# Projecting each query and key once and fetching the rotation partner by a transfer between rows of SBUF

**Trace summary.** One profiled execution on the slowest core, in us unless ns is written; L12 is line 12 of the kernel. 1 busy time (PEld: TensorE's weight loads), 2 busy tenths in 40 slices (PEclk: granted clock), 3 DMA queues, 4 the chain that ended last, 5 costly groups with the idle time before them and its releaser, 6 DMA issues.

```text
span 704.8 us, 14391 instructions
## 1 busy us (share of the span) xinstructions
PE 573.2 (81%) x5064; PEld 449.8 (64%) x5064; DVE 357.3 (51%) x806; ACT 273.7 (39%) x742; POOL 294.0 (42%) x365
## 2 busy tenths in 40 slices
PE   3987989999567757799999999998849449999990
PEld 3875777898345544566666566666528439999980
DVE  5545454465342354454765476636554714445613
ACT  2324454443134222354444444444422124544430
POOL 6176200530361554553656365635420673025035
PEclk9988999999789876899999999999977769999996
DMA  8432333331000000000000000000000123223212
GB/s 332 164 112 83 117 103 109 101 90 43 12 12 4 17 8 8 9 1 1 2 2 1 2 1 3 1 2 1 3 0 1 43 82 91 61 73 104 64 64 71
DMA packets 36356, 35.23 MB, mean 50 GB/s; under 512 B 5888, under 2 KB 29568, under 8 KB 35904
## 3 DMA queue, kind: packets, MB, share of 16 engines
q1 hardware_dynamic: 32192, 25.91, 12.0%
q0 software_dynamic: 4096, 8.40, 3.8%
HBM read 19.99 MB, written 14.29 MB: 49 GB/s over the span
## 4 chain that ended last, share of the span: by engine, by line
PE 68%; DVE 12%; issue 7%; POOL 6%; DMA 4%; ACT 2%; POOLq 0%; SPq 0%; DVEq 0%; ACTq 0%
PE O L324 11%; PE A L230 11%; PE A L232 8%; PE A L231 8%; PE O L280 3%; DMA yg<-returned,slot_i 3%; DVE o_lo L722 3%; PE T L317 3%; PE S L368 3%; PE Y L317 3%; PE Y L230 2%; PE O L404 2%; POOL sent L1025 2%; POOL yg L1042 2%; DVE area_t L722 2%
## 5 line engine op out<-in xcount | busy, mean ns | idle before, releaser
L722 DVE TENSOR_TENSOR area_t<-A,tables 128x512 f32<-128x512 f32 x128 | 87.4, 688 | 100.9 <-PE A L232 100.3
L1042 POOL DMA_INDIRECT yg<-returned,slot_i x64 | 61.4, 960 | 147.2 <-DMA returned<-yb 117.4
L636 ACT ACTIVATE probs<-S,neg_max 128x80 f32<-128x80 f32 x256 | 59.5, 344 | 107.6 <-DVE neg_max L870 107.6
L324 PE MATMUL O<-w,area_q 128*128 x736 | 97.6, 276 | 1.4 <-ACT yb L607 1.2
L324 PEld LDWEIGHTS O<-w,area_q 128*128 128x128 f32 x736 | 89.5, 192 | 2.2 <-issue 2.1
L230 PE MATMUL A<-xt_hi,wa_hi 128*128 128x512 f32 x128 | 63.7, 498 | 28.9 <-DVE area_t L722 22.2
L1025 POOL DMA_INDIRECT sent<-x_hat,slot_i x64 | 62.7, 979 | 55.9 <-DVE slot_i L808 37.3
L1060 POOL TENSOR_TENSOR k_rot<-area_t 128x512 f32<-128x512 f32 x32 | 41.2, 1288 | 87.1 <-DVE area_t L722 87.1
L601 ACT ACTIVATE area_p<-A 128x512 f32<-128x512 f32 x92 | 55.0, 598 | 43.8 <-PE A L232 43.8
L1058 POOL TENSOR_TENSOR area_q<-area_t 128x512 f32<-128x512 f32 x32 | 40.9, 1278 | 67.1 <-DVE area_t L722 67.1
L232 PE MATMUL A<-xt_hi,wa_lo 128*128 128x512 f32 x128 | 54.2, 424 | 0.0
(11 more groups left out here) (141 smaller groups left out, 1208.5 us busy)
## 6 DMA issues: line engine op xcount, KB each, us to landing
xb<-sent SPq DMA_DIRECT2D x92, 64.0 KB, 2.0
returned<-yb SPq DMA_DIRECT2D x92, 64.0 KB
area_v<-wa_in SPq DMA_DIRECT2D x12, 256.0 KB, 2.9
area_v<-w_in SPq DMA_DIRECT2D x9, 256.0 KB, 4.7
sent<-area_v SPq DMA_DIRECT2D x2, 1024.0 KB, 10.5
w<-w_in SPq DMA_DIRECT2D x1, 2048.0 KB, 12.2
x<-x_in SPq DMA_DIRECT2D x4, 256.0 KB, 4.3
sent<-x_hat,slot_i POOLq DMA_INDIRECT x64, 2.2
```

The lines of the kernel that those rows point to most:

```text
L324: ins = nc.tensor.matmul(out[:, 0, 0:P], h_turned[:, n % 2, j * P:(j + 1) * P], w2[:, bass.ds(offsets[n] + j * P, P)], start=j == 0, stop= ...
L636: ins = nc.scalar.activation(probs[:, u % 2, slot, p, :], psum["S"][:, slot, p * KW:(p + 1) * KW], ACT.Exp, bias=neg_max[:, u % 2, slot, p ...
L722: return nc.vector.tensor_tensor(out, a, b, op)
L1042: nc.gpsimd.indirect_dma_start(out=yg[:, r % RING, c, :], out_offset=None, in_=returned[h], in_offset=bass.IndirectOffsetOnAxis(ap=slot_i[ ...
```

**Timings so far.**

| | before |
|---|---|
| time, median of 3 executions | 710.86 us (707.59 to 712.96) |
| the profiled execution's own time | 706.63 us |
| its span in the profile | 704.8 us |
| busy share of PE, DVE, ACT, POOL | 81%, 51%, 39%, 42% |
| granted clock, mean of the span | 0.916 |
| attention, first part (183 to 275 us) | PE busy 62.61 of 92 us, granted clock 0.81 |
| attention, next part (275 to 320 us) | PE busy 38.03 of 45 us, granted clock 0.89 |
| attention, settled (320 to 480 us) | PE busy 147.31 of 160 us, granted clock 1.00 |
| end of attention and what follows (480 to 540 us) | PE busy 44.25 of 60 us, granted clock 0.83 |
| one gather on GpSimd | 0.96 us, 64 in the whole kernel |

**Computes.**

```
x = x + 0.5 * ffn(layernorm(x))
x = x + attn(layernorm(x))
x = x + 0.5 * ffn(layernorm(x))

attn: x = x * rsqrt(mean(x*x) + eps) * g_norm
      q, k, v = split(x @ W_qkv)                  # 16 heads of 64 channels
      q = q * cos + rotate_half(q) * sin          # rotate_half: (t0, t1) -> (-t1, t0) for each
      k = k * cos + rotate_half(k) * sin          #   pair of neighbouring channels
      q, k, v -> segments of 64 tokens; k, v get 16 learned rows in front
      out = softmax(mask(q k^T / 8)) v
      return out @ W_out
ffn:  shared expert + sum of the top 2 of 8 experts, weighted by a softmax of their gates
```

**Modification.** The weights of queries and keys keep the channels in their own order, each unit has one projection of queries and one of keys, and the attention weights shrink from twelve blocks of 512 columns to eight (`QK_COLS` halves). ScalarE copies each projection from PSUM into SBUF (`take_projection`), SyncE issues two transfers that write rows 0, 2, 4, ... of the copy to rows 1, 3, 5, ... of a second tile and the reverse (`fetch_partners`), VectorE multiplies both tiles by cosine and sine in one instruction of 128x1024 (`rotate`), and GpSimd adds the halves. The slots are laid out anew: scores follow the projection by three slots instead of one, turned probabilities by four, outputs by five. ScalarE's exponentials are divided into two parts with the output copy between. GpSimd issues the gathers of three tiles before the first slot, and in each slot the gather for three tiles on.

```diff
 ROUNDER = 8388608.0
-QK_COLS = 2 * P
+QK_COLS = P
 K_AT = HP * QK_COLS
...
 RING = 4
 AHEAD = 6
+GATHERS_AHEAD = 3
 WRAP = N + SEG
+
+S_LAG, T_LAG, O_LAG = 3, 4, 5
+SLOTS = UNITS + O_LAG + 2
...
         area_v = sb("area_v", [P, 2 * NT * N])
-        area_t = sb("area_t", [P, 4, N])
+        area_t = sb("area_t", [P, 8, N])
         area_q = sb("area_q", [P, 2, N])
         area_p = sb("area_p", [P, 2, N])
         values = area_v[:].rearrange("p (a b c) -> p a b c", a=NT, b=2)
         staging = [area_v[:, i * N:(i + 1) * N] for i in range(STAGES)]
         zeros = area_v[:, STAGES * N:]
-        turned = area_t
+
+        rot = area_t[:].rearrange("p (a b c) n -> p a b c n", a=2, b=2)
         hid = area_t
...
         ld_yg = [sem(f"ld_yg{i}") for i in range(RING)]
         xb_hi_made, combined, st_out = sem("xb_hi_made"), sem("combined"), sem("st_out")
-        k_free, q_made, k_made, max_made, exp_made, inv_made, p_made = (
-            sem("k_free"), sem("q_made"), sem("k_made"), sem("max_made"), sem("exp_made"), sem("inv_made"), sem("p_made"))
+        ld_partner = [[sem(f"ld_partner{i}{j}") for j in range(2)] for i in range(2)]
+        rot_made = sem("rot_made")
+        q_made, k_made, max_made, exp_made, inv_made, p_made = (
+            sem("q_made"), sem("k_made"), sem("max_made"), sem("exp_made"), sem("inv_made"), sem("p_made"))
         o_hi_made, wout_done, att_made = sem("o_hi_made"), sem("wout_done"), sem("att_made")
...
         def last_product(role, g):
-            return ("proj", (g + 1) * HP - 1, 3) if role == 1 else ("up", role // 2, g, FJ - 1)
+            return ("proj", (g + 1) * HP - 1, 1) if role == 1 else ("up", role // 2, g, FJ - 1)
...
                     wait_taken(pe, ("norm", norm_index(1, g)))
                 out = begin_ring(("proj", u, j))
-                at = (0, K_AT)[j // 2] + hp * QK_COLS + j % 2 * P
+                at = (0, K_AT)[j] + hp * QK_COLS
                 finish(split3(out[:], wa(wa_hi, at, P), wa(wa_lo, at, P), xt_hi[g % 2][:, 0:N], xt_lo[g % 2][:, 0:N]), ("proj", u, j))
...
             def attention():
                 prep(1, 0)
-                for s in range(UNITS + 5):
+                for s in range(SLOTS):
+                    if 0 <= s - S_LAG < UNITS:
+                        scores(s - S_LAG)
                     if s < UNITS:
                         project(s, 0)
-                    if 0 <= s - 3 < UNITS:
-                        if (s - 3) % HP == 0:
-                            make_values((s - 3) // HP)
-                        weigh(s - 3)
+                    if 0 <= s - O_LAG < UNITS:
+                        if (s - O_LAG) % HP == 0:
+                            make_values((s - O_LAG) // HP)
+                        weigh(s - O_LAG)
                     if s < UNITS:
                         project(s, 1)
-                    if 0 <= s - 1 < UNITS:
-                        scores(s - 1)
-                    if s < UNITS:
-                        project(s, 2)
-                    if 0 <= s - 3 < UNITS:
-                        times_w_out(s - 3)
-                    if s < UNITS:
-                        project(s, 3)
-                    if 0 <= s - 2 < UNITS:
-                        turn_probs(s - 2)
-                    if s >= HP + 3 and (s - HP - 3) % HP == 0:
-                        turn_attention((s - HP - 3) // HP)
+                    if 0 <= s - T_LAG < UNITS:
+                        turn_probs(s - T_LAG)
+                    if 0 <= s - O_LAG < UNITS:
+                        times_w_out(s - O_LAG)
+                    if s >= HP + O_LAG and (s - HP - O_LAG) % HP == 0:
+                        turn_attention((s - HP - O_LAG) // HP)
                     if s % HP == HP - 2 and s < UNITS - HP:
...
             for i in range(STAGES, FE):
                 load_weights(i)
+            def fetch_partners(u):
+                for i in range(2):
+                    wait_taken(sp, ("proj", u, i))
+                    own, other = rot[:, u % 2, i, 0, :], rot[:, u % 2, i, 1, :]
+                    for odd in range(2):
+                        sp.dma_start(other[odd::2], own[1 - odd::2]).then_inc(ld_partner[i][u % 2], 16)
+
             blocks(0)
+            for u in range(UNITS):
+                fetch_partners(u)
             blocks(1)
...
                             taken[turn[("v", g, p, odd)][0]], 1)
-            def exps(u):
+            def take_projection(u, i):
+                out = wait_made(act, ("proj", u, i))
+                if u >= 2:
+                    act.wait_ge((q_made, k_made)[i], u - 1)
+                nc.scalar.activation(rot[:, u % 2, i, 0, :], out[:], ACT.Copy).then_inc(taken[turn[("proj", u, i)][0]], 1)
+
+            def exps(u, slots):
                 act.wait_ge(max_made, u + 1)
                 if u >= 2:
                     act.wait_ge(p_made, u - 1)
-                for slot in range(2):
+                for slot in slots:
                     for p in range(NT):
                         ins = nc.scalar.activation(probs[:, u % 2, slot, p, :], psum["S"][:, slot, p * KW:(p + 1) * KW],
                                                    ACT.Exp, bias=neg_max[:, u % 2, slot, p:p + 1])
-                ins.then_inc(taken["S"], 1)
+                if slot == 1:
+                    ins.then_inc(taken["S"], 1)
...
             def attention():
                 prep(1, 0)
-                for s in range(UNITS + 5):
-                    if 0 <= s - 3 < UNITS:
-                        if (s - 3) % HP == 0:
-                            take_values((s - 3) // HP)
-                        output_hi(s - 3)
-                    if 0 <= s - 1 < UNITS:
-                        exps(s - 1)
-                    if 0 <= s - 2 < UNITS:
-                        take_probs(s - 2)
-                    if s >= HP + 2 and (s - HP - 2) % HP == 0:
-                        take_attention((s - HP - 2) // HP)
+                for s in range(SLOTS):
+                    if s < UNITS:
+                        take_projection(s, 0)
+                    if 0 <= s - S_LAG < UNITS:
+                        exps(s - S_LAG, [0])
+                    if 0 <= s - O_LAG < UNITS:
+                        if (s - O_LAG) % HP == 0:
+                            take_values((s - O_LAG) // HP)
+                        output_hi(s - O_LAG)
+                    if 0 <= s - S_LAG < UNITS:
+                        exps(s - S_LAG, [1])
+                    if s < UNITS:
+                        take_projection(s, 1)
+                    if 0 <= s - T_LAG < UNITS:
+                        take_probs(s - T_LAG)
+                    if s >= HP + O_LAG - 1 and (s - HP - O_LAG + 1) % HP == 0:
+                        take_attention((s - HP - O_LAG + 1) // HP)
                     if s % HP == HP - 2 and s < UNITS - HP:
...
                         combine(f, b // 2)
-            def rotate(u, j):
-                out = wait_made(dve, ("proj", u, j))
-                if j == 0 and u:
-                    dve.wait_ge(q_made, u)
-                if j == 2 and u:
-                    dve.wait_ge(k_made, u)
-                table = tables[:, j:j + 1, :].broadcast_to([P, 2, N // 2])
-                tt(turned[:, j, :].rearrange("p (b n) -> p b n", b=2), out[:].rearrange("p (b n) -> p b n", b=2), table,
-                   ALU.mult).then_inc(taken[turn[("proj", u, j)][0]], 1)
+            def rotate(u, i):
+                dve.wait_ge(ld_partner[i][u % 2], 32 * (u // 2 + 1))
+                part = rot[:, u % 2, i].rearrange("p c (b n) -> p c b n", b=2)
+                table = tables[:, 2 * i:2 * i + 2, :].unsqueeze(2).broadcast_to([P, 2, 2, N // 2])
+                tt(part, part, table, ALU.mult).then_inc(rot_made, 1)
...
                 normalise(1, 0)
                 prep(1, 0)
-                for s in range(UNITS + 5):
-                    if s < UNITS:
-                        rotate(s, 0)
-                        rotate(s, 1)
+                for s in range(SLOTS):
+                    if 0 <= s - S_LAG < UNITS:
+                        find_max(s - S_LAG)
                     if 0 <= s - 1 < UNITS:
-                        find_max(s - 1)
-                    if 0 <= s - 3 < UNITS:
-                        output_lo(s - 3)
-                    if s < UNITS:
-                        rotate(s, 2)
-                        rotate(s, 3)
+                        rotate(s - 1, 0)
+                    if 0 <= s - O_LAG < UNITS:
+                        output_lo(s - O_LAG)
                     if 0 <= s - 1 < UNITS:
-                        invert_sums(s - 1)
+                        rotate(s - 1, 1)
+                    if 0 <= s - S_LAG < UNITS:
+                        invert_sums(s - S_LAG)
                     if s < TH:
                         combine(0, TH + s)
-                    if s >= HP + 3 and (s - HP - 3) % HP == 0:
-                        add_attention((s - HP - 3) // HP)
+                    if s >= HP + O_LAG and (s - HP - O_LAG) % HP == 0:
```

(46 more changed lines are left out.)

**Forecast.** The prediction took TensorE to pace the settled attention units, then TensorE and VectorE nearly balanced. It summed 711 - 42 (units) - 25 (gathers) + 5 (slots, transfers) = 649, then 645 us with some clock back; 8 in 10 between 615 and 682.

**Effect.** Change in run time: -9.4%.

| | before | after |
|---|---|---|
| time, median | 709.23 us (4 executions, 705.94 to 712.96) | 642.41 us (4 executions, 640.56 to 646.44) |
| ratio to before, 95% interval | | 0.906 [0.900, 0.913] |
| span in the profile | 704.8 us | 640.5 us |
| busy share of PE, DVE, ACT, POOL | 81%, 51%, 39%, 42% | 81%, 59%, 47%, 49% |
| granted clock, mean | 0.916 | 0.922 |

The kernel became 66.8 us faster by the medians and 64.3 us in the two profiled executions, nearly all of it between the weighing of the first unit and that of the last: 292.8 us before, 229.0 after. What lies ahead of the first weighing and behind the last one differs by 2 us at most.

What follows compares the result with a forecast made beforehand.

Steps and rivals of the forecast that it cites:

- TensorE sets the pace of the settled units: Attention stage, settled part before the change: one unit takes 7.93 us, nearly all of it TensorE matmuls end to end.
- A unit becomes 1.3 us shorter, 32 times, 42 us: Attention units: two of four projections removed, about 1.5 us less TensorE; about 6.6 us per unit expected, saving 42 us.
- TensorE and VectorE nearly balanced at 6.6 us: Settled attention units: about 6.6 us per unit expected, with VectorE needing 5.4 to 6.1 us.
- Of the gathers' 37 us of waiting 25 come back, and 4 us by the clock: First eight units: early gathers recover 25 of VectorE's 37.0 us wait; early stage's clock recovery takes 649 to 645 us.
- Two more slots and the first transfers cost 5 us: Attention stage: two more slots to drain and the first row transfers cost back perhaps 5 us.
- The transfers between rows have slack: Attention units: the four row transfers per unit have a slot or more of slack before the rotation needs them.
- the strongest way to slower: Longer ScalarE-transfer-VectorE-GpSimd chain stalls every slot, TensorE's clock falls: 9.5 us per unit, about 725 us; slower overall 0.05.
- The rotation costs VectorE 1.4 to 1.7 us: VectorE, each unit: four rotations of 0.688 us become two of twice the size from SBUF, each 1.4 to 1.7 us.

**Why the prediction was right, and which terms were off.**

The forecast was 645 us with 615 to 682 around it; the kernel took 642.4 (709.2 before). Two causes make nearly all of it. The first, and the largest single one, is the gathers: with them issued three tiles ahead and nothing else changed, the kernel before fell from 710.0 to 671.0 us, by 39.1 us; put back in the changed kernel, they cost 29.4 of the 66.8. The second is the shorter unit of attention, 6.49 us instead of 7.93, by fewer projections and a new order of the slots together.

**TensorE sets the pace of the settled units: right.** Before, a unit of 7.93 us had one wait, 0.66 us ahead of the output product. With the two partner projections cut to 8 columns, which takes 0.9 us from TensorE, a unit fell by 0.87 us.

**A unit becomes 1.3 us shorter, 32 times, 42 us: the size was right, the reason only in part.** The unit became 1.44 us shorter; from the weighing of the first unit to that of the last, the changed kernel took 229.0 us and the kernel before with only its gathers ahead 269.3, a difference of 40.3. But the sum booked it all to the projections that TensorE no longer makes. With each projection of the changed kernel made twice, so that TensorE again does four, a unit took 7.20 us: so the new order has 0.73 us of its own, because it keeps TensorE without a wait when it has four projections to make, and 0.71 us come from the projections. In the old order the products count for more: there the 0.9 us that were cut gave 0.87. How the 1.44 us divide thus depends on which step is taken first, and a full cut in the old order wasn't run. In the whole time, making each projection twice cost 14.9 us (657.3). The new order alone, with gathers and projections as before, was worth 26.8 us (681.8), and 13.7 us where the gathers were early in both kernels (671.0 and 657.3).

**TensorE and VectorE nearly balanced at 6.6 us: near in size, only in part right in kind.** A unit of 6.49 us is limited by a ring of hand-overs through three engines, none of which is full. The changed kernel's timelines show one turn of it. TensorE, 380 to 400 us, where the scores of two neighbouring units start:

```profile
385.39 0.45 PE L369 MATMUL S<-mask_bf,ident_bf 128*128 128x320 bf16 x2
...
391.88 0.44 PE L369 MATMUL S<-mask_bf,ident_bf 128*128 128x320 bf16 x2
```

ScalarE in between:

```profile
387.47 0.60 ACT L646 ACTIVATE area_t<-A 128x512 f32<-128x512 f32 x1 [1.95 <-PE A L239]
387.96 0.98 ACT L654 ACTIVATE probs<-S,neg_max 128x80 f32<-128x80 f32 x4
388.80 0.62 ACT L675 ACTIVATE o_hi<-O 128x512 fp32r<-128x512 f32 x1
```

VectorE behind ScalarE:

```profile
389.46 0.69 DVE L747 TENSOR_TENSOR o_lo<-O,o_hi 128x512 fp32r<-128x512 f32 x1 [0.86 <-ACT o_hi L675]
```

Scores start at 385.39 and the first projection is behind them on TensorE. ScalarE takes it at 387.47, then four exponentials, then the outputs, until 389.42; VectorE has waited 0.86 us for that and makes the remainder from 389.46 to 390.15; TensorE has waited 0.72 us for it and needs until 391.88 for the turning and the output product, and only then come the next scores. 391.88 less 385.39 is 6.49. The weighing, which the output copy also needs, ends only 0.12 us before that copy starts, so the first projection stands on the ring by TensorE's own program too. And VectorE is close behind: in the unit before, its rotation took 2.10 us and ended at 382.97, where ScalarE's copy ended at 382.94, so it made the remainder without a wait. In this reading a second projection that is repeated costs nothing (it fits in the 0.72 us) and a first one that is repeated costs all of its 0.7 us: together the 0.71 us that were measured, though the two weren't repeated singly. It is also why the two savings of a unit, 1.5 us of products and 0.7 us of waiting, gave 1.44 and not 2.2.

**Of the gathers' 37 us of waiting 25 come back, and 4 us by the clock: undersized in the old order, right in the new.** The waiting itself went whole: VectorE waited 2.0 us for gathered rows in the changed kernel, where it had been 37.0. In the kernel before, the early gathers were worth 39.1 us; taken back from the changed kernel, they cost 29.4 (671.8), which is the 25 and the 4 of the sum. The 12 us were held back because GpSimd still has to issue the gathers, and in the changed kernel that price is seen at the start of the stage. GpSimd's timeline there:

```profile
176.79 1.06 POOL L1061 DMA_INDIRECT yg<-returned,slot_i  x1 [1.77 <-DMA returned<-yb]
...
187.78 1.26 POOL L1077 TENSOR_TENSOR area_q<-area_t 128x512 f32<-128x512 f32 x1
...
203.93 1.86 POOL L1061 DMA_INDIRECT yg<-returned,slot_i  x1 [0.31 <-issue]
```

TensorE behind it:

```profile
207.76 1.06 PE L385 MATMUL O<-ident,pm_probs 128*64 128x128 f32 x4 [4.41 <-POOL own_probs L1089]
```

From 176.79 until the scaling that TensorE waits for here, GpSimd goes from one instruction to the next with pauses of 0.3 us at most; 14 issues of gathers take 17 of these 31 us. The chain of work that ended last in the stretch from 176 to 225 us, followed back, lies on GpSimd all that time. In the kernel before with early gathers the chain of the same stretch runs mainly through TensorE, VectorE and ScalarE. And the clock gave something back: TensorE's granted clock was 0.80 from 178 to 241 us and 0.79 from there to 275 in the kernel before, 0.84 and 1.00 in the changed one.

**Two more slots and the first transfers cost 5 us: undersized if the gathers are taken first.** From the first projection to the first weighing the changed kernel takes 42.1 us (178.70 to 220.77), the kernel before with its gathers ahead 27.7 (182.63 to 210.36). It starts 3.9 us sooner (why, no run isolates), so it is 10.4 us behind at its first weighing. GpSimd's issues, shown above, lie in these 42.1 us; what the two slots cost without them, no run shows.

So the sum came out right, but its terms can't be judged one by one. With the gathers taken first, -39 stands against -25, -40 against -42 for the units and +10 against +5 for the start, about -69 in all against a measured -67, and the errors nearly cancel, which is luck. With the gathers taken last, the rest of the change gave 38.2 us (710.0 to 671.8) where the sum had 42 less 5, and the gathers 29.4 where it had 29. What the sum didn't have is the new order of the slots as a gain of its own; that fewer projections alone would have made the same size isn't shown.

**The transfers between rows have slack: right.** VectorE waited 2.7 us for all of them, and the stall in every slot that was named as the strongest way to slower didn't come: from 320 to 400 us TensorE's granted clock was 1.00. **The rotation costs VectorE 1.4 to 1.7 us: right**, 1.59 us on average.

Open is how the 26.8 us (13.7 with early gathers) of the new order divide between the order itself, ScalarE's emptying of the projections and the deeper pipeline; the settled unit names 0.73 us of each unit, and the runs don't split it further. And with the gathers ahead, the old order with narrow partner products took 648.8 us, only 6.4 us above the changed kernel, a difference that isn't clear of noise (the intervals of the two ratios, 0.915 [0.911, 0.919] and 0.906 [0.900, 0.913], overlap a little). The changed kernel wins 16.2 us from the first weighing to the last (229.0 against 245.3) and reaches its first weighing 10.2 us later: in the whole time, what the new order wins in its settled units it spends largely on its longer start.

**What to carry to other kernels.**

A wait that stands in the order of an engine's program delays all that is behind it, and can be had back by issuing the transfer some slots sooner; in the changed kernel that was worth more (29.4 us) than dropping half of the projections of queries and keys (14.9). But ask who issues the transfers: here the early issues went onto an engine that then held the start of the stage. When an engine's products are taken away, look for the ring of hand-overs that will set the pace next: the saving ends where the ring begins, and a wait that was harmless before may be most of it. Price a deeper software pipeline by its first units too, at the pace of the engine that is slowest there: with two slots more of distance the first weighing came 14 us later after the first projection than in the shallow one.

**What the runs showed of the hardware.**

In the changed kernel VectorE's rotation, which now reads both its inputs from SBUF, and GpSimd's operations hold each other up. The rotation takes 1.22 us when nothing is in its way, but 1.59 on average, and GpSimd's copy of the extra keys rose from 306 ns on average to 675, at the same size; its largest scaling rose from 1,041 to 1,240 ns. VectorE's rotations in two neighbouring slots of the changed kernel, timeline, 380 to 400 us:

```profile
380.87 2.10 DVE L747 TENSOR_TENSOR area_t<-area_t,tables 128x1024 f32<-128x1024 f32 x1
...
387.36 1.24 DVE L747 TENSOR_TENSOR area_t<-area_t,tables 128x1024 f32<-128x1024 f32 x1
```

GpSimd's operations beside them, the same timeline:

```profile
380.84 1.04 POOL L1089 TENSOR_TENSOR own_probs<-probs,row_inv 128x512 f32<-128x512 f32 x1
381.85 1.27 POOL L1069 TENSOR_SCALAR k_rot<-pmk_sb 128x128 f32<-128x128 f32 x1
...
387.47 2.03 POOL L1089 TENSOR_TENSOR own_probs<-probs,row_inv 128x512 f32<-128x512 f32 x1
389.47 0.29 POOL L1069 TENSOR_SCALAR k_rot<-pmk_sb 128x128 f32<-128x128 f32 x1
```

In the first slot GpSimd's scaling starts at 380.84, the rotation 0.03 us later takes 2.10 us instead of 1.24, and GpSimd's copy behind the scaling, 0.29 us in the next slot, takes 1.27 and ends 0.15 us after the rotation. In the second slot the rotation starts first, at 387.36, and takes 1.24 us; now the scaling needs 2.03 us instead of 1.04 and ends 0.90 us after it. That looks like one waiting for the other's whole instruction rather than the two sharing. The Trainium skill, "SBUF — State Buffer", section "SBUF: two separate sides", says that VectorE and GpSimd have one pair of ports in common, and that a VectorE operation with two inputs from SBUF and a GpSimd operation that reads SBUF lock each other out for the whole instruction, the first one winning; this trace agrees, with the 2.10 and 2.03 us above. Before, the rotation read PSUM and took 688 ns. In the settled units it cost little, since neither engine was full: TensorE's wait was 0.72 us behind the rotation of 2.10 us as behind that of 1.24.

The issue of a gather on GpSimd was stretched likewise: 0.95 us when no rotation ran beside it, 1.70 to 1.86 us beside rotations at the start of the stage. There it cost time: four such issues added 3.4 us to the work that GpSimd had to get through before TensorE could go on.
